# New instruction sequences for five engines in a layered attention and feed-forward kernel

### What is the reference?

```python
xn = _layernorm(x)                       # x: 8 x 256 x 512
qkv = xn @ Wqkv                          # 32 heads of 16, one k and one v head
scores = einsum('bqhd,bkd->bhqk', q, k) * scale + alibi   # causal
attn = einsum('bhqk,bkd->bqhd', softmax(scores), v) @ Wo
mid = einsum('tf,erf->ter', xn, A)       # 4 experts of rank 16, the top 2 gated by softmax
delta = sum_e gates * einsum('ter,eor->teo', mid, B) * SCALE
x = x + attn + delta
xn = _layernorm(x)
p = softmax(q[d] * k[e] * scale)         # per token, d and e run over 16
o = sum_e p * v[e]                       # the same for all 32 heads
gate = xn @ (gate_wq * gate_scale).T     # 512 -> 1792
up = xn @ (up_wq * up_scale).T
x = x + o + (silu(gate) * up) @ (down_wq * down_scale).T
```

### Which lines change?

All five sequences in `QUEUES` are replaced; each holds the same steps as before in another order. In POOL's sequence the first two `late` loads now stand ahead of `norm`. In SP's, `nm` of batch item 1 now stands after three of the four `q` stores of chunk 1 and ahead of that chunk's `x_load`; it stood behind the four and behind `x_load`. In TensorE's, `nmT` of batch item 1 has six `exp` steps of item 0 behind it, where it had three. The planner's own clock no longer stretches TensorE's steps between 25 and 125 us by 1.25, and two of its rules are altered; these rules make no instruction by themselves. The sequences of ACT and DVE, and most of TensorE's, are left out here.

```diff
@@ -120,76 +120,76 @@
...
     "PE": """
-        xT0*2 tok norm xT0 q0 xT0 norm2 q0 tok q0 kT*2 max*16 q0 max*2 nm0 q0 max*2 exp max*4 exp*2 q0 exp*2 q0 exp pv
-        exp max*2 exp max q0 exp pv exp*2 max exp pv xT0 max xT0 midT max pv tok max*2 xT0*2 max*4 nm0 tok exp*2 max*2
-        qa max exp norm2 qa q exp*2 q max*3 pv max qa max*3 q qa q max cmax exp max*2 exp max*2 exp max*2 exp pv nmT
-        exp*3 kT pv exp*2 pv exp attT*2 exp*2 xT0 exp xT0 exp max*4 xT0 outa out pv max*2 exp max pv exp max xT0 outa
...
-        attT*2 up*2 outa*2 out*2 gate*2 up*2 xT1*2 gate up tok1 gate*2 up*2 gate*2 up half half2 gate half3 down up*2
+        xT0*2 tok norm xT0 q0 norm2 xT0 q0*2 kT tok max*11 kT max*5 q0 nm0 max*3 q0 max*3 exp*2 max*2 q0 exp*2 q0 exp*2
+        max*3 pv exp q0 exp*3 max pv exp*2 max*4 pv xT0*2 midT pv tok xT0 max*3 xT0 norm2 nm0 max*4 exp*2 tok qa exp*2
+        max q max*2 qa max*4 q exp max qa max*3 q exp max*2 pv max qa q nmT cmax exp*3 pv exp*3 pv exp*2 kT pv exp
+        attT*2 exp*2 xT0*2 exp max*4 xT0 outa out exp pv exp pv max*2 xT0 max exp outa max exp max*2 out max exp*2 pv qa
...
+        half exp half2 pv midT half3 exp*2 up exp down half exp*2 pv up exp half2 pv gate pv half3 down gate attT*2 up*2
+        outa out outa out gate*2 up*2 xT1*2 gate up tok1 gate*2 up*2 gate*3 half half2 up half3 down up*2 gate*2 up*2
+        half*2 half2*2 half3*2 down*2 half half2 half3 down
...
     "POOL": """
-        start ln0*2 turn ln0*2 norm turn norm2 turn*2 late lo*3 late lo exp*2 lo exp*2 ln0 exp*3 ln0 exp ln0*2 exp*4
-        ffn_load*8 late*7 norm2 exp*4 lo*4 exp*8 ln0*3 exp*3 lo exp*3 ln0 setup2 ln1 exp*5 ln1 exp*12 up*2 exp*4 up
-        ffn_load*4 up exp*6 up exp*2 ln0 exp*4 ln1 up*2 ln0*2 att4 ln0 ln1 exp*10 up*2 exp*8 up ln1 up exp*2 ln1 up*2
...
+        start ln0*4 turn*2 late*2 norm turn norm2 lo*2 turn lo*3 exp*6 ln0*2 exp*3 ln0 exp*3 ffn_load*8 ln0 late*7 norm2
+        exp*4 lo*5 exp*9 ln0*2 exp ln0 exp*2 ln0 exp*2 setup2 exp*6 ln1*2 exp*12 up*2 exp*2 ffn_load*3 up exp up
...
     "SP": """
-        x_load tables place*4 x_load place*2 hot place*2 wo x1_load*2 q*4 x_load nm gather nm gather x1_load*2 q x_load
-        q*2 x1_load down*2 nm q x1_load gather nm q gather q x1_load*2 nm down q*2 down gather x1_load down x1_load nm
-        gather down*3 x1_load*4 nm down x1_load down*3 x1_load down*4
+        x_load tables place*4 hot x_load place*4 wo x1_load*3 q*3 nm q x_load x1_load gather nm gather q*3 x_load down
+        nm x1_load q x1_load*2 gather q nm q gather q down*3 x1_load*2 nm q gather x1_load down x1_load down nm down
+        x1_load gather nm down*2 x1_load*2 down x1_load down*2 x1_load down*4
         """,
@@ -275,7 +275,7 @@
             t, _, e = min(ahead)
             assert t < math.inf, {e: q[:1] for e, q in queues.items()}
             step = queues[e].pop(0)
-            end[e, step] = free[e] = t + cost(e, step) * (1.25 if e == "PE" and 25 < t < 125 else 1.0)
+            end[e, step] = free[e] = t + cost(e, step) * (1.0 if e == "PE" and 25 < t < 125 else 1.0)
             orders[e].append((t, step))
             if e == "PE" and step[0] in POOL_OF:
                 banks[kind_of(step)].append(step)
@@ -347,7 +347,7 @@
     for g in range(NHG):
         for w in range(3):
             u = 3 * (i * NHG + g) + w
-            p.add("PE", ("exp", i, g, w), *([] if w else [dve("nm0", 0, g // 4)] if i == 0 and g % 4 == 0 else [sp("nm", i, gap=2.8)] if i and g == 0 else []))
+            p.add("PE", ("exp", i, g, w), *([] if w else [dve("nm0", 0, g // 4)] if i == 0 and g % 4 == 0 else [sp("nm", i, gap=6.0 if i == 1 else 2.8)] if i and g == 0 else []))
             after = [pe("exp", i, g, w)]
             if u >= ESLOTS:
                 v = u - ESLOTS
@@ -477,7 +477,7 @@
                 p.add("ACT", ("squares", m), act("start", gap=0.0), at=(7.5, 8.2, 10.3, 12.0)[m])
             p.add("PE", ("norm",), act("squares", NK - 1))
             p.add("DVE", ("norm",), pe("norm"))
-            p.add("POOL", ("norm",), dve("norm"))
+            p.add("POOL", ("norm",), dve("norm"), pool("late", 1, gap=0.0))
             p.add("DVE", ("scale",), pool("norm"))
             p.add("DVE", ("scaled",), dve("scale"))
             p.add("DVE", ("tables",), sp("x_load", 0, gap=0.0), at=4.7)
```

More of the change, by code:

```diff
@@ L122 @@
     "PE": """
-        xT0*2 tok norm xT0 q0 xT0 norm2 q0 tok q0 kT*2 max*16 q0 max*2 nm0 q0 max*2 exp max*4 exp*2 q0 exp*2 q0 exp pv
-        exp max*2 exp max q0 exp pv exp*2 max exp pv xT0 max xT0 midT max pv tok max*2 xT0*2 max*4 nm0 tok exp*2 max*2
-        qa max exp norm2 qa q exp*2 q max*3 pv max qa max*3 q qa q max cmax exp max*2 exp max*2 exp max*2 exp pv nmT
-        exp*3 kT pv exp*2 pv exp attT*2 exp*2 xT0 exp xT0 exp max*4 xT0 outa out pv max*2 exp max pv exp max xT0 outa
-        max*2 out exp*2 pv max qa max*2 exp q exp max*3 exp qa exp q exp xT1*2 exp max*2 pv qa tok1 pv exp max exp q exp
@@ L128 @@
[L128 to L142, removed]
@@ L143 @@
-        exp*2 gate pv gate exp outa*2 exp out*2 exp*2 up*2 gate xT1 pv gate pv up exp xT1 up gate exp midT tok1 exp up
-        exp gate*2 exp pv half exp*2 half2 up pv exp*2 half3 down half exp half2 exp*2 pv half3 exp down pv gate*2 pv up
-        attT*2 up*2 outa*2 out*2 gate*2 up*2 xT1*2 gate up tok1 gate*2 up*2 gate*2 up half half2 gate half3 down up*2
-        half half2 half3 down gate*2 up*2 half half2 half3 down half half2 half3 down
+        xT0*2 tok norm xT0 q0 norm2 xT0 q0*2 kT tok max*11 kT max*5 q0 nm0 max*3 q0 max*3 exp*2 max*2 q0 exp*2 q0 exp*2
@@ new lines @@
+        max*3 pv exp q0 exp*3 max pv exp*2 max*4 pv xT0*2 midT pv tok xT0 max*3 xT0 norm2 nm0 max*4 exp*2 tok qa exp*2
+        max q max*2 qa max*4 q exp max qa max*3 q exp max*2 pv max qa q nmT cmax exp*3 pv exp*3 pv exp*2 kT pv exp
+        attT*2 exp*2 xT0*2 exp max*4 xT0 outa out exp pv exp pv max*2 xT0 max exp outa max exp max*2 out max exp*2 pv qa
+        exp q max exp*2 qa q max exp*2 pv max xT1 max xT1 pv qa exp max*2 q exp max exp max midT max*2 gate*2 exp*2 nmT
+        pv tok1 up*2 exp*2 gate pv exp gate kT up exp pv exp gate up tok gate attT exp attT up*2 exp pv exp max tok max
@@ new lines @@
+        exp max*2 exp qa pv max*2 exp max gate max exp q max exp max up max exp max*2 pv outa exp max*2 exp out max*2
+        exp outa pv exp max out max*2 exp*2 half half2 pv xT0 half3 max down half nmT xT0 half2 exp half3 xT0*2 down
+        exp*2 pv qa xT1*2 qa exp q tok1 q gate exp*2 qa q pv gate exp midT up*2 kT exp*2 pv gate*2 exp max attT*2 up*2
+        exp max exp pv max*2 outa max*3 out exp max exp max*3 outa max*4 out exp*2 gate*2 pv max exp up*2 exp midT pv
+        max*2 exp max gate max*2 exp up pv exp xT1*2 half exp*2 half2 pv half3 nmT exp*2 down tok1 exp gate exp*2 pv
@@ new lines @@
+        half exp*2 half2 half3 pv gate pv exp*2 down tok kT up*2 attT*2 gate*2 exp*2 up*2 max pv tok exp*2 qa max*2 q
+        exp*2 outa max*4 exp out exp pv max*4 pv exp outa max*2 exp*2 max*3 out exp max*2 exp max*2 pv max exp gate*2
+        exp gate pv exp up exp*2 midT up nmT up exp xT1*2 half half2 exp*2 pv half3 exp tok1 exp down pv gate*3 exp*2 kT
+        pv up half exp attT*2 half2 half3 down pv up*2 exp outa max*4 outa exp max*4 out exp max*3 exp max out max*2 pv
+        max exp gate max exp*2 up exp gate exp pv max*2 up exp*2 gate max*2 midT gate up max pv exp*2 up nmT exp half
@@ new lines @@
+        xT1*2 pv exp*2 half2 half3 pv exp*2 down gate exp*2 up tok1 pv exp*2 half pv exp half2 half3 down kT gate*2 max
+        up attT*2 max exp max*2 exp up pv max exp outa max*3 exp*2 max outa out exp*2 max*3 out max*4 pv exp gate*2
+        exp*2 up pv max*2 exp max*2 pv exp up exp gate xT1*2 gate exp*2 up*2 max exp pv exp gate tok1 exp*2 gate pv nmT
+        half midT half2 exp*2 up half3 pv exp up pv exp down gate attT*2 exp*2 half up exp half2 half3 down exp outa exp
+        pv exp out gate exp pv outa exp out exp*2 up exp gate up gate up pv xT1*2 gate up gate exp*2 tok1 gate pv exp*2
@@ L147 @@
+        half exp half2 pv midT half3 exp*2 up exp down half exp*2 pv up exp half2 pv gate pv half3 down gate attT*2 up*2
+        outa out outa out gate*2 up*2 xT1*2 gate up tok1 gate*2 up*2 gate*3 half half2 up half3 down up*2 gate*2 up*2
+        half*2 half2*2 half3*2 down*2 half half2 half3 down
         """,
     "ACT": """
-        start squares xT0*2 squares*3 tables xT0 squares2 xT0 q0*3 kT hi*4 kT q0 hi nm0 q0 exp*3 q0 exp mix exp q0 exp*3
-        q0 exp*4 xT0*2 midT xT0*2 nm0 squares2*2 exp*4 q*2 hi*4 q hi exp q exp*4 nmT exp*3 kT exp*3 attT*2 exp*2 xT0*2
@@ L151 @@
[L151 to L159, removed]
+        start squares xT0*2 squares*3 tables squares2 q0*2 xT0*2 q0 kT hi*5 kT q0 nm0 q0 exp*2 q0 exp*2 q0 exp*2 mix exp
@@ new lines @@
+        q0 exp*5 xT0*2 midT squares2*2 xT0*2 nm0 exp*4 q hi*4 q*2 hi exp*2 nmT q exp*7 kT exp*2 attT*2 exp xT0*2 exp*2
```

(40 more changed lines are left out.)

### What does the profiler show before the change?

One profiled execution on the slowest core, in us unless ns is written; L12 is line 12 of the kernel. 1 busy time (PEld: TensorE's weight loads), 2 busy tenths in 40 slices (PEclk: granted clock), 3 DMA queues, 4 the chain that ended last, 5 costly groups with the idle time before them and its releaser, 6 DMA issues.

```text
span 618.5 us, 14498 instructions
## 1 busy us (share of the span) xinstructions
PE 579.1 (94%) x5689; PEld 425.1 (69%) x5689; DVE 475.6 (77%) x1041; ACT 383.1 (62%) x707; POOL 368.3 (60%) x378
## 2 busy tenths in 40 slices
PE   4888788599999999999999999999999999999997
PEld 3765644457887568776968677867776787679763
DVE  7879888699898876998798379797976774776542
ACT  5585578658687267677676666766767757533310
POOL 4447857666585844695477627884748748623212
PEclk9977799699999999999999999999999999999999
DMA  7135998500686035005500570035001000100000
GB/s 164 46 91 107 240 238 128 58 2 3 76 145 128 1 73 53 3 2 58 68 2 2 72 105 2 1 41 137 2 2 38 19 1 2 50 4 1 1 35 34
DMA packets 79495, 34.49 MB, mean 56 GB/s; under 512 B 55916, under 2 KB 70604, under 8 KB 79364
## 3 DMA queue, kind: packets, MB, share of 16 engines
q1 hardware_dynamic: 73236, 25.14, 23.6%
q0 software_dynamic: 2352, 7.18, 5.5%
q10 hardware_dynamic: 3840, 1.26, 1.1%
HBM read 28.58 MB, written 7.34 MB: 58 GB/s over the span
## 4 chain that ended last, share of the span: by engine, by line
PE 72%; DVE 18%; issue 3%; SPq 3%; ACT 2%; DMA 1%; POOL 0%; DVEq 0%; ACTq 0%
PE B_bank L1351 27%; PE B_bank L1372 13%; PE A_bank L1303 7%; PE E_bank L1256 5%; PE A_bank L1276 5%; PE B_bank L1228 4%; PE A_bank L1194 4%; DVE mx L1645 3%; SPq L764 2%; DMA qq<-nmp 1%; PE A_bank L1145 1%; PE B_bank L1325 1%; PE B_bank L1339 1%; PE B_bank L1187 1%; PE A_bank L1287 1%
## 5 line engine op out<-in xcount | busy, mean ns | idle before, releaser
L944 POOL TENSOR_TENSOR probs<-e,probs 128x512 f16<-128x512 f32 x192 | 227.4, 1196 | 98.1 <-ACT probs L1064 97.1
L1351 PE MATMUL B_bank<-xs,wgu 128*128 128x256 f16 x1792 | 207.8, 273 | 0.7 <-DVE hf L1752 0.7
L1351 PEld LDWEIGHTS B_bank<-xs,wgu 128*128 128x128 f16 x1792 | 173.4, 98 | 24.0 <-DVE hf L1752 1.0
L1063 ACT ACTIVATE e<-E_bank,wn 128x512 f32<-128x512 f32 x192 | 132.6, 691 | 79.1 <-PE E_bank L1256 45.9
L1064 ACT ACTIVATE probs<-E_bank,wn 128x512 f16<-128x512 f32 x192 | 132.7, 691 | 0.0
L958 POOL TENSOR_TENSOR hbuf<-hf,hbuf 128x512 f16<-128x512 f32 x56 | 65.3, 1172 | 91.9 <-ACT hbuf L1102 91.9
L1372 PE MATMUL B_bank<-wd,hbuf 128*128 128x512 f16 x448 | 103.6, 379 | 0.0
L1645 DVE TENSOR_REDUCE mx<-B_bank 128x2 f32<-128x448 f32 (+10 forms) x179 | 95.5, 576 | 7.0 <-PE B_bank L1228 6.1
L1256 PE MATMUL E_bank<-qq,kk 128*128 128x256 f16 (+1 forms) x320 | 70.2, 300 | 9.3 <-DMA qq<-nmp 6.5
L1372 PEld LDWEIGHTS B_bank<-wd,hbuf 128*128 128x128 f16 x448 | 43.0, 98 | 44.6
L1112 ACT ACTIVATE ebuf<-B_bank,sgx 128x256 f32<-128x256 f32 x112 | 46.2, 477 | 40.9 <-PE B_bank L1351 40.9
(11 more groups left out here) (216 smaller groups left out, 683.0 us busy)
## 6 DMA issues: line engine op xcount, KB each, us to landing
x<-in_x SPq DMA_DIRECT2D x20, 256.0 KB, 4.1
qq<-q_parts SPq DMA_DIRECT2D x18, 256.0 KB
out_y<-x SPq DMA_DIRECT2D x16, 256.0 KB, 2.2
xa<-in_x SPq DMA_DIRECT2D x12, 256.0 KB, 4.9
q_parts<-qs SPq DMA_DIRECT2D x48, 64.0 KB, 3.6
wgu<-in_gate_w POOLq DMA_DIRECT2D x4, 448.0 KB, 10.6
wgu<-in_up_w POOLq DMA_DIRECT2D x4, 448.0 KB, 11.8
wd<-in_down_w POOLq DMA_DIRECT2D x4, 448.0 KB, 8.9
```

Of the source, the lines that this page charges most:

```text
L944: pool.tensor_tensor(probs[:, u % PSLOTS, 1, :], e32[:, w, :], probs[:, u % PSLOTS, 0, :], ALU.subtract).then_inc(s_lop, 1)
L1063: act.activation(e32[:, w, :], psum("exp", i, g, w)[:, :], ACT.Exp, scale=wn[:, 7:8])
L1351: mm = pe.matmul(psum(name, u, i)[:, a * SEQ:(a + 1) * SEQ].rearrange("p (t n) -> p t n", t=NU), wgu[:, m, k, (2 * i + a) * P:(2 * i + a + ...
```

### How long did it take before?

| | before |
|---|---|
| time, median of 3 | 620.2 us (619.12 to 620.59) |
| profiled execution: time, span | 620.53 us, 618.5 us |
| PE busy | 579.1 us, 94% |
| DVE busy | 475.6 us, 77% |
| ACT busy | 383.1 us, 62% |
| POOL busy | 368.3 us, 60% |
| mean granted TensorE clock | 0.972 |
| chain that ended last | PE 72%, DVE 18%, issue 3%, SP queue 3%, ACT 2%, DMA 1% |

### Did it help?

Run time stayed within half a per cent, down by 0.48%.

The kernel after takes 616.8 us (616.6 to 617.1, 4 runs) against 620.4 us for the kernel before (4 runs): a ratio of 0.9952, with a 95% interval of 0.9933 to 0.997. The medians lie 3.6 us apart; the ratio of 0.9952 stands for 3.0 us. The profiled execution of after took 617.1 us, with a span of 615.1 us.

What follows compares the result with a forecast made beforehand. TensorE was taken as the bound from 124 us on, with gains only in the opening, where it waits at less clock. The terms -4.5 - 1.5 + 1 = -5 turn 620.2 into 615.2 us, range 609.5 to 620.0.

Steps and rivals of the forecast that it cites:

- The bound behind 124 us only shifts: From 124 us on: TensorE is the bound, working 341.84 of 346 us at full clock; this bulk only shifts.
- The store of the maxima, 4.5 us: Opening, batch item 1: store ahead of the x load removes up to 6.3 of 6.5 us wait; 4.5 counted.
- The clock, 1.5 us back: From 104 to 124 us: with the hole gone, the clock of 0.66 falls for a shorter time; 1.5 us back.
- The scale loads, under 1 us: Opening, POOL: two scale loads ahead of norm, which ended its wait at 17.37 us; under 1 us later.
- The way to the slower side: From 31 to 77 us: starved TensorE, clock low longer, all gain given back, 623 us; chance of slower 0.10.

### Why the time was as forecast, though its main step was wrong

The forecast was 615.2 us (609.5 to 620.0), faster; the kernel took 616.8 us. The place, the opening, was right. The reason given for most of the gain was not, and that the number came near was luck: of the 5 us of the forecast, 4.5 stood for a step for which the runs found no gain, and the step that gained was not in it.

- **The bound behind 124 us only shifts: held.** TensorE is 99% busy there in both kernels (341.84 and 342.62 of 346 us). With the opening of the kernel before and the rest of after, the ratio was 1.0009 (0.9991 to 1.0027). From the start of the scores of batch item 2 to the end of the span it was 497.1 us before and 496.8 after.
- **The store of the maxima, 4.5 us: the step that failed.** SP stores the row maxima of batch item 1, and TensorE waited 6.5 us for it. The forecast took this wait as the largest of the opening (only the 7.8 us of the start-up are longer) and booked most of its length as gain. The wait did vanish. But with the store put ahead of the x load in the kernel before, and nothing else, the ratio was 1.0001 (0.998 to 1.0023), and with the store put back in after it stayed 0.9961 (0.9947 to 0.9975) although the 6.3 us wait was there again. A gain of 4.5 us (0.7%) fits neither interval; one of 1 us would fit both. The idle time only moved: the scores of batch item 2 need query rows that SP gathers from HBM, and TensorE waits 5.4 us for these in after and 2.5 us with the store alone moved. Here the removed wait was worth no more than the distance to the next input that was late. That input was not late before: in the kernel before, the DMA engines had run empty by 117 us and TensorE reached these scores at 121.4 without a wait. With the store alone moved the gather was issued at nearly the same time (106.7 and 106.9 us), but the DMA engines were still 0.49 busy from 117 to 118 us. Why the gather then ended later stays open.
- **The main cause of the gain, about half of it, which the forecast did not name.** The queries of the first chunk come from eight groups of matmuls (query steps), whose results DVE and ScalarE evict, that is copy out of their PSUM bank. In the kernel before, DVE evicts its half of the seventh only behind the instructions that gate the low-rank branch, at 54.48 us, 4.7 us after ScalarE's half was ready. TensorE waits 2.33 us for that bank, and again 2.33 us in the three other profiled kernels that keep this order. Its granted clock falls from 1.00 (52 to 54 us) to 0.56 and then 0.50, which is 1.2 GHz, and the eighth step takes 3.78 us instead of 1.99: it ends at 58.8 us, in after at 54.7. The wait for DVE was in the trace of the kernel before, the second longest single wait of TensorE in the opening, behind the start-up. With this one eviction moved ahead of the block in the kernel before, the kernel took 0.9976 of its time (0.9957 to 0.9995), half of the gain. With the block put back ahead of the eviction in after, it took 1.0051 (1.0033 to 1.0069), 1% more than after (1.0051 / 0.9952 = 1.010). That is more than the change gained, since the block then also waited 1.82 us for ScalarE and TensorE 3.73 us for the bank: it shows that this place sets the time, not that it is worth 1%. With the order of after up to 58 us and that of before behind it, the kernel took 0.9965 (0.9946 to 0.9985).
- **How so early a delay reached the end.** With the one eviction moved, the eighth query step ended 5.1 us earlier, the scores of batch item 2 began 2.1 us earlier, and the time fell by 0.24%, or 1.5 us, so the delay did not count in full. The loads of the large weights wait for the placing of these queries, their copy into the rows that the scores read (first load at 66.7 us before, 64.7 after, 64.2 with the one move, 69.9 with it undone). They keep the DMA engines full to about 90 us (a share of 1.05 from 86 to 90 in the kernel before), and the query stores and the gather of item 2 stand behind them. That the delay is handed on by the DMA engines is read from these times, not isolated by a run. It can as well be the engines' own fixed sequences that hand it on: with the one eviction moved, TensorE's 1.64 us wait for DVE near 88 us came 2.2 us earlier too (86.17 instead of 88.41 us).
- **The clock, 1.5 us back: missed.** Between 104 and 124 us the clock was 0.64, no better than 0.66 before, since the hole had only moved. Over the first 124 us it was 0.86 in both kernels: from 31 to 77 us it rose from 0.78 to 0.85, from 77 to 104 us it fell from 1.00 to 0.89. TensorE's busy time, 579.4 us against 579.1, shows nothing given back; what shrank was its idle time. Where the eighth query step ran, from 50 to 62 us, the clock was 0.94 and had been 0.72. Single executions differ there: it was 0.84 with the store put back in after, without the 2.33 us wait, and 0.86 with the output-projection scales moved in the kernel before, with the wait. The Trainium skill, "TensorE: Matmul & The Clock Gate", section "What's actually happening", states that the clock has two levels and that activity releases the throttle. The trace agrees: in the kernel before, the granted clock stood at 1.00 from 52 to 54 us and at 0.50 from 56 to 58 us, behind TensorE's wait.
- **The scale loads, under 1 us: mis-sized.** These two small loads were put ahead of the weights' norm step on POOL, which began 2.4 us later (19.74, it was 17.37), and TensorE had done 18.6 us of work by 31 us instead of 19.8. Part of it is DVE's new order, since POOL waited 1.43 us for DVE there; the two were not told apart. After the next 19 us the lag was down to about 0.8 us (36.28 and 37.12 us of work by 50 us).
- **The way to the slower side** was a starved TensorE at low clock between 31 and 77 us. The reverse happened: 0.85 instead of 0.78 there, and 40.4 us of work instead of 38.7.

What stays open is the other half of the gain. The one move gives 0.24%, the opening of after up to 58 us 0.35%, the whole opening 0.25% and the full change 0.48%, and their intervals overlap. The three kernels that hold the orders of after both in the opening and behind it, with that eviction ahead of the block, lie at 0.9946 to 0.9961, the three with a better opening and the old orders behind it at 0.9965 to 0.9976; with overlapping intervals this is a hint that the orders behind add something once the opening is faster, and no more. Moving the block of output-projection scales was worth nothing (1.0005 when moved in the kernel before, 0.9946 when moved back in after).

### What carries over to other kernels?

Rank waits by what hangs on them, not by length: follow the delayed step to its stores and loads and to the next input that is late, before its length is booked as a gain. Where engines keep a fixed order, look for an eviction that stands behind a long block of unrelated work while another engine waits for its bank; here a wait of 2.3 us for one was worth 0.24%, where a wait of 6.5 us further on was worth nothing that the runs resolve. Before crediting a change with a wait that vanished, make that change alone, and undo it alone; and see in the trace whether the undoing brought a wait of its own.

### What did the runs show of the hardware?

A short wait of TensorE can cost more than its length. After the 2.33 us wait the same eight matmuls took 3.78 us instead of 1.99, so 4.1 us in all, and again with a wait of 3.73 us. In the four profiled kernels with the 2.33 us wait they took 3.78 us three times and 3.52 us once, in those without it 1.96 or 1.99 us. The windows of the kernel before:

```profile
52.00:54.00 2.00, 0.68 (x7) 0.34 (x6) 1.93 (x3) 1.97 (x4) 2.00 (x2) 1.00 1.34 256
54.00:56.00 2.00, 0.99 (x2) 0.84 (x3) 1.97 (x6) 0.41 (x1) 1.72 (x3) 0.56 0.85 164
56.00:58.00 2.00, 2.00 (x6) 1.62 (x5) 1.93 (x7) 0.00 (x0) 1.92 (x4) 0.50 0.77 160
```

The third number from the end is the granted clock. TensorE was busy for 0.68 and 0.99 of 2 us as it fell from 1.00 to 0.56, and from 56 to 58 us it was fully busy at half speed. Not every such hole does this. From 86 to 90 us, with a wait of 1.64 us in it, the clock stayed at 1.00:

```profile
86.00:88.00 2.00, 0.77 (x8) 0.45 (x6) 1.90 (x7) 0.99 (x3) 0.92 (x1) 1.00 1.03 375
88.00:90.00 2.00, 0.94 (x26) 0.72 (x27) 2.00 (x5) 2.00 (x4) 0.81 (x1) 1.00 1.07 325
```

Some DVE instructions stretch while POOL computes. The two gating instructions on lines 1605 and 1606 took 1.12 and 1.26 us in the kernel before and 0.35 and 0.48 us in after. POOL's rows, first of the kernel before, then of after:

```profile
51.90 3.67 POOL L944 TENSOR_TENSOR probs<-e,probs 128x512 f16<-128x512 f32 x3
```

```profile
53.98 0.23 POOL L931 TENSOR_SCALAR rs<-mv 128x1 f32<-128x1 f32 x1
54.29 0.57 POOL L933 TENSOR_TENSOR rs<-rs,mhalf 128x1 f32<-128x1 f32 x1
54.84 0.37 POOL L931 TENSOR_SCALAR rs<-mv 128x1 f32<-128x1 f32 x1
55.29 0.65 POOL L933 TENSOR_TENSOR rs<-rs,mhalf 128x1 f32<-128x1 f32 x1
```

In the kernel before they ran beside POOL's 128x512 instructions, in after (at 55.16 and 55.55 us) beside 128x1 ones. The Trainium skill, "SBUF — State Buffer", section "SBUF: two separate sides", states that DVE and GpSimd share one port pair as an exclusive lock. The trace agrees: 1.12 and 1.26 us are each about one POOL instruction (3.67 / 3 = 1.22 us). The eviction on line 1555, which reads PSUM, was not stretched: it took 0.47 us at 54.48 beside the same POOL instructions, as elsewhere. Small instructions are hit as well: three on 128x2 (lines 1437 to 1439) took 1.08 to 1.11 us each in the kernel before, beside POOL's 128x512 instructions, and 0.16 us each where POOL was idle.

An earlier start of stores can be lost before the last of them. With the scales of the output projection moved behind the query evictions, the 16 query stores began 1.9 us earlier (87.5 instead of 89.4 us), but in that execution the weight loads ahead of them had begun 0.9 us later (67.55, it was 66.66); the 16 issues took 17.0 us instead of 13.6 and ended 1.5 us later. The first three took 6.3 us of the queue instead of 3.4, while the DMA engines were full (a share of 1.00 or more to 92 us). The last query eviction of DVE also came 2.2 us later (99.27, it was 97.10). Which of the two cost the lead was not told apart.
